# Digit counting moved into setup by nibble one-hots, and a new calendar for the sort, the clears and the sums

## What was changed

Setup: the edge lists are loaded first, and part of the weights are loaded by the scalar engine's queue. DVE splits each key into four nibbles and makes 16-wide one-hots; TensorE multiplies the high-nibble one-hots by the low-nibble ones (25 products for each digit, eight tiles at a time), DVE keeps the diagonal blocks and adds them, and one matmul for each digit spreads the 256 counts to all partitions. Node stage: the 256-wide counting is gone; `first_places()` runs ahead of the first tile; pass 1 starts at tile 1, pass 2 at 111, the tables at 221, the sums at 223 with 14 edge tiles in ten node tiles instead of 16; the same cleared bytes go out in 19 stores over 19 rounds instead of 15.

```diff
+        CLEARS = 19
+                for to, vec in ((tmp_i[:, 0, :], src), (tmp_i[:, 1, :], dst), (ew[:, :], edge_weight)):
+                    sp.dma_start(to[:, 0:EC], vec[0:P * EC].rearrange("(p t) -> p t", p=P)).then_inc(key_sem, 16)
...
             def _(act):
+                def load(dst_, src_):
+                    act.dma_start(dst_, src_).then_inc(edge_sem, 16)
...
-                dve.wait_ge(in_sem, loaded)
+                dve.wait_ge(key_sem, 96)
+                for n in range(4):
+                    st.done(v.tensor_single_scalar(nib_i[:, n, :], tmp_i[:, 0, :], 4 * n, ALU.arith_shift_right))
...
+                for n in range(4):
+                    v.tensor_tensor(oh4[:, n, :, :], nib[:, n, :].unsqueeze(2).to_broadcast([P, ET, 16]),
+                                    iota_d[:, 0:16].unsqueeze(1).to_broadcast([P, ET, 16]), ALU.is_equal)\
+                        .then_inc(planes_ready, 1)
...
+                for d in range(2):
+                    pe.wait_ge(planes_ready, 2 * d + 2)
+                    for t in range(0, ET, 8):
+                        m = 16 * min(8, ET - t)
+                        ins = t_.matmul(bank[4 + d][0:m, 0:m],
+                                        oh4[:, 2 * d + 1, t:t + m // 16, :].rearrange("p t a -> p (t a)"),
+                                        oh4[:, 2 * d, t:t + m // 16, :].rearrange("p t a -> p (t a)"),
+                                        start=t == 0, stop=t + 8 >= ET, skip_group_check=True)
+                    ins.then_inc(nibbles_counted, 1)
+                for d in range(2):
+                    pe.wait_ge(spread_ready, d + 1)
+                    t_.matmul(bank[6][:, d * DIG:(d + 1) * DIG], one_row[:, 0:P],
+                              spread_counts[:, d, :, :].rearrange("p a b -> p (a b)"), start=True, stop=True)\
+                        .then_inc(counted, 1)
...
-        CNT, FIRST, SORT1, SORT2, TABLES, SUMS, FIX = 0, 43, 45, 149, 251, 253, 382
-        PER = {CNT: 4 * CR, SUMS: RS // 2}
+        SORT1, SORT2, TABLES, SUMS, FIX = 1, 111, 221, 223, 382
+        PER = {SUMS: 7}
...
-                    sp.dma_start(c_main[:, bass.ds(j * ZT, ZT), 0, :],
-                                 zero_row[:, :].unsqueeze(1).to_broadcast([P, ZT, U])).then_inc(c_zeroed, 16)
+                    lo, hi = j * NT // CLEARS, (j + 1) * NT // CLEARS
+                    sp.dma_start(c_main[:, lo:hi, 0, :],
+                                 zero_row[:, :].unsqueeze(1).to_broadcast([P, hi - lo, U])).then_inc(c_zeroed, 16)
...
-                def count_tile(t, q):
-                    if after(t, CR):
-                        dve.wait_ge(oh_used, t - (CR - 1))
-                    for d in range(2):
-                        ins = v.tensor_scalar(oh[:, q, d * DIG:(d + 1) * DIG], iota_d[:, :],
-                                              dig[:, d, bass.ds(t, 1)], None, ALU.is_equal)
-                    ins.then_inc(oh_ready, 1)
...
-                    if now < FIRST:
-                        for t in tiles_of(now, CNT):
-                            if t < ET:
-                                count_tile(t, t % CR)
-                    if now == FIRST:
-                        first_places()
...
+                first_places()
                 hround = [0]
```

More of the change, by code:

```diff
@@ L180, in build @@
         down_back = sb("down_back", [P, P], F16)
-        in_sem = sem("inputs_loaded")
+        in_sem, key_sem, edge_sem = sem("inputs_loaded"), sem("keys_loaded"), sem("edge_weights_loaded")
         const_ready = sem("const_ready")
@@ L186, in build @@
         c_zeroed = sem("c_zeroed")
-        ZT = 26
-        assert NT % ZT == 0
+        CLEARS = 19
+        nib_i = tmp("nib_i", [P, 4, ET], I32)
+        nib = tmp("nib", [P, 4, ET], F16)
+        oh4 = tmp("oh4", [P, 4, ET, 16], F16)
+        own_block = tmp("own_block", [P, 8])
+        own_high = tmp("own_high", [P, 16])
+        blocks = tmp("blocks", [P, 2, 8, 16])
+        counts = tmp("counts", [P, 2, 16])
+        spread_counts = tmp("spread_counts", [P, 2, 16, 16])
+        planes_ready, nibbles_counted, spread_ready, counted = (sem(n) for n in (
+            "planes_ready nibbles_counted spread_ready counted").split())
         dve1 = sem("dve1")
@@ L202, in load @@
                     n[0] += 1
+                for to, vec in ((tmp_i[:, 0, :], src), (tmp_i[:, 1, :], dst), (ew[:, :], edge_weight)):
+                    sp.dma_start(to[:, 0:EC], vec[0:P * EC].rearrange("(p t) -> p t", p=P)).then_inc(key_sem, 16)
+                load(nv[:, 0:NT], node_vec[0:P * NT].rearrange("(p t) -> p t", p=P))
                 sp.wait_ge(const_ready, 1)
[L205 to L211, removed]
+                for to, vec in ((tmp_i[:, 0, :], src), (tmp_i[:, 1, :], dst), (ew[:, :], edge_weight)):
+                    sp.dma_start(to[0:ER, EC:ET], vec[P * EC:E].unsqueeze(1)).then_inc(key_sem, 16)
                 load(nv[:, NT:NT + 1], node_vec[N - P:N].unsqueeze(1))
@@ L217, in _ @@
                 load(w_nb[:, :, 256:384], W_nb.rearrange("(c k) m -> k c m", k=P))
[L218 to L234, removed]
                 load(bias_all[:, 0:256], b_mean.partition_broadcast(P))
@@ L245, in _ @@
                 hop = Steps(pool, pool_hop)
-                hop.done(g.memset(ew[:, :], 0.0))
+                hop.done(g.memset(ew[:, EC:ET], 0.0))
+                hop.done(g.memset(tmp_i[:, 0, EC:ET], N))
+                hop.done(g.memset(tmp_i[:, 1, EC:ET], 0))
                 hop.done(g.memset(zero_row[:, :], 0.0))
-                hop.done(g.iota(tmp_i[:, 0, :], pattern=[[0, ET]], base=N, channel_multiplier=0))
-                hop.done(g.iota(tmp_i[:, 1, :], pattern=[[0, ET]], base=0, channel_multiplier=0))
                 hop.wait()
@@ L270, in _ @@
                 st = Steps(act, act1)
+                m = [0]
+                def load(dst_, src_):
+                    act.dma_start(dst_, src_).then_inc(edge_sem, 16)
+                    m[0] += 1
+                for c in range(2):
+                    load(w1f[:, c, :].rearrange("k (h m) -> k h m", h=HEADS),
+                         W1[:, c * P:(c + 1) * P, :].rearrange("h k m -> k h m"))
+                with nc.allow_non_contiguous_dma(reason="1024 biases, once"):
+                    for h in range(HEADS):
+                        load(b1c[:, 2 * h:2 * h + 2], b1[h].rearrange("(c p) -> p c", p=P))
+                for h in range(HEADS):
+                    load(w2f[:, 2 * h:2 * h + 2, :], W2[h].rearrange("(c k) m -> k c m", k=P))
+                load(a1f[:, :, :], A1[:, 0:P, :].rearrange("h k m -> k h m"))
+                for h in range(HEADS):
+                    load(a1e[:, h * ATT:(h + 1) * ATT], A1[h, P, :].partition_broadcast(P))
+                    load(a2b[:, h * ATT:(h + 1) * ATT], A2[h, :, 0].partition_broadcast(P))
+                    load(ab1b[:, h * ATT:(h + 1) * ATT], ab1[h].partition_broadcast(P))
+                with nc.allow_non_contiguous_dma(reason="512 biases, once"):
+                    for s in range(2):
+                        load(b2c[s * FEAT:(s + 1) * FEAT, :], b2.rearrange("h f -> f h"))
+                load(ab2b[:, :], ab2.rearrange("h a -> (h a)").partition_broadcast(P))
+                edge_loaded = 16 * m[0]
                 act.wait_ge(in_sem, loaded)
@@ L275, in _ @@
                     st.done(nc.scalar.activation(gates[:, :, k], gates[:, :, 2], ACT.Copy, bias=1.0, scale=-1.0))
+                act.wait_ge(edge_sem, edge_loaded)
                 st.done(nc.scalar.activation(w1h[:, :, :], w1f[:, :, :], ACT.Copy))
@@ L285, in _ @@
                 st = Steps(dve, dve1)
-                dve.wait_ge(in_sem, loaded)
-                dve.wait_ge(const_ready, 2)
-                st.done(v.tensor_copy(rec[:, :, 0], tmp_i[:, 0, :]))
-                st.done(v.tensor_copy(rec[:, :, 1], tmp_i[:, 1, :]))
-                st.done(v.tensor_copy(rec[:, :, 2], ew[:, :]))
+                dve.wait_ge(key_sem, 96)
+                for n in range(4):
+                    st.done(v.tensor_single_scalar(nib_i[:, n, :], tmp_i[:, 0, :], 4 * n, ALU.arith_shift_right))
@@ new lines, in _ @@
+                st.done(v.tensor_copy(rec[:, :, 0], tmp_i[:, 0, :]))
+                st.wait()
+                st.done(v.tensor_single_scalar(nib_i[:, :, :], nib_i[:, :, :], 15, ALU.bitwise_and))
+                st.done(v.tensor_copy(rec[:, :, 1], tmp_i[:, 1, :]))
+                st.wait()
+                st.done(v.tensor_copy(nib[:, :, :], nib_i[:, :, :]))
+                st.done(v.tensor_copy(rec[:, :, 2], ew[:, :]))
+                st.wait()
+                dve.wait_ge(const_ready, 2)
@@ new lines, in _ @@
+                for n in range(4):
+                    v.tensor_tensor(oh4[:, n, :, :], nib[:, n, :].unsqueeze(2).to_broadcast([P, ET, 16]),
+                                    iota_d[:, 0:16].unsqueeze(1).to_broadcast([P, ET, 16]), ALU.is_equal)\
+                        .then_inc(planes_ready, 1)
```

(50 more changed lines are left out.)

## What the kernel has to compute

```python
neighbor_sum = segment_sum(x[dst], src, N);  deg = maximum(segment_sum(1, src, N), 1)
mean_neighbor = neighbor_sum / deg
h_mean = (x + mean_neighbor) * 0.5 @ W_mean + b_mean
h_concat = concat(x @ W_ego + b_ego, mean_neighbor @ W_nb + b_nb)
x = layernorm(x + (1 - gate) * h_mean + gate * h_concat)          # gate = sigmoid(node_vec)
# per head: feats = relu(x @ W1 + b1) @ W2 + b2
# e = leaky_relu(relu([feats[src], feats[dst], w] @ A1 + ab1) @ A2 + ab2);  w = exp(e - max(e))
# h = segment_sum(w * feats[dst], src) / (segment_sum(w, src) + 1e-10)
x = layernorm(x + concat(h of 4 heads))
```

## Baseline

| what | value |
|---|---|
| time, median of 3 | 3448.78 us |
| profiled execution: its time / its span | 3449.07 / 3447.4 us |
| busy share PE / DVE / ACT / POOL | 90 / 78 / 54 / 51 % |
| mean granted clock of TensorE | 0.974 |
| first work of DVE in setup (it waits for the last load, `bias_all`) | 35.0 us |
| scatters of pass 1, first to last start | 205.0 to 479.2 us |
| scatters of pass 2, first to last start | 503.7 to 750.1 us |
| index tables, last instruction starts | 767.0 us |
| transpose at node tile 382, after the sums (L1089) | 1288.2 us |

### One profiled run, no edit

One profiled execution on the slowest core, in us unless ns is written; L12 is line 12 of the kernel. 1 busy time (PEld: TensorE's weight loads), 2 busy tenths in 40 slices (PEclk: granted clock), 3 DMA queues, 4 the chain that ended last, 5 costly groups with the idle time before them and its releaser, 6 DMA issues. The chain is left out here.

```text
span 3447.4 us, 58164 instructions
## 1 busy us (share of the span) xinstructions
PE 3118.5 (90%) x15903; PEld 2162.8 (63%) x15903; DVE 2705.1 (78%) x9307; ACT 1865.0 (54%) x4206; POOL 1770.4 (51%) x1691
## 2 busy tenths in 40 slices
PE   4988889959999994999999999999999999995775
PEld 2455557636655552777777777777777777773432
DVE  4989979965544553888888888888888888877997
ACT  2456657746666663444445444454444454443886
POOL 0046657767777764444444444444444444411776
PEclk9999999989999996999999999999999999998998
DMA  5899996646666664333333333333333333313986
GB/s 155 289 330 346 349 318 202 203 133 224 224 217 223 224 216 143 124 122 109 116 122 116 119 110 117 122 116 118 109 120 120 117 115 111 121 64 109 281 265 192
DMA packets 289035, 597.13 MB, mean 173 GB/s; under 512 B 41262, under 2 KB 198746, under 8 KB 288886
## 3 DMA queue, kind: packets, MB, share of 16 engines
q1 hardware_dynamic: 212774, 362.51, 31.8%
q0 software_dynamic: 75744, 232.45, 21.0%
q10 hardware_dynamic: 368, 0.52, 0.0%
HBM read 287.39 MB, written 322.05 MB: 177 GB/s over the span
## 5 line engine op out<-in xcount | busy, mean ns | idle before, releaser
L1172 POOL TENSOR_TENSOR u_hc<-u_hc 128x1536 f32<-128x1536 f32 x98 | 270.3, 2758 | 758.8 <-DVE u_h L1282 735.0
L983 PE MATMUL bank<-w_node,xT 128*128 128x384 f32 x1564 | 577.6, 495 | 36.6 <-ACT bank L570 36.6
L1224 ACT ACTIVATE hidT<-bank,b1c 128x512 f32<-128x512 f32 x392 | 268.3, 684 | 535.1 <-PE bank L1394 534.9
L1394 PE MATMUL bank<-xh,w1h 128*128 128x512 f32 x1568 | 537.8, 424 | 18.3 <-DVE xl L1311 14.4
L1394 PE MATMUL bank<-xh,w1l 128*128 128x512 f32 x1568 | 493.9, 396 | 0.0
L1394 PE MATMUL bank<-xl,w1h 128*128 128x512 f32 x1568 | 493.5, 396 | 0.0
L1305 DVE TENSOR_SCALAR hidT<-bank,b1c 128x512 f32<-128x512 f32 x392 | 294.4, 751 | 202.4 <-PE bank L1394 199.2
L570 ACT ACTIVATE bank<-bias_all 128x512 f32<-128x512 f32 x391 | 234.4, 600 | 349.8 <-DVE H L682 349.1
L983 PEld LDWEIGHTS bank<-w_node,xT 128*128 128x128 f32 x1564 | 283.2, 194 | 181.1 <-ACT bank L570 39.8
L1408 PE MATMUL bank<-hidT,w2f 128*64 128x256 f32 x3136 | 381.7, 385 | 0.9 <-issue 0.9
L1320 DVE STREAM_TRANSPOSE feat<-catT 32x256 f32<-32x256 f32 x784 | 342.6, 437 | 17.1 <-ACT catT L1233 3.0
(11 more groups left out here) (270 smaller groups left out, 6413.5 us busy)
## 6 DMA issues: line engine op xcount, KB each, us to landing
hc_tab<-H SPq DMA_DIRECT2D x78, 960.0 KB
hc_tab<-zero_row SPq DMA_DIRECT2D x15, 4992.0 KB
er<-edge_tab SPq DMA_DIRECT2D x98, 512.0 KB
X<-in_x SPq DMA_DIRECT2D x78, 640.0 KB
out_x<-O SPq DMA_DIRECT2D x78, 640.0 KB, 3.2
edge_tab<-u_x SPq DMA_DIRECT2D x98, 256.0 KB, 2.2
edge_tab<-feat SPq DMA_DIRECT2D x98, 256.0 KB, 2.2
u_hc<-hc_tab,u_idx POOLq DMA_INDIRECT x392, 4.4
```

What stands on the lines that cost most here:

```text
L983: ins = t_.matmul(p[:, 0:384], xT[t // 2 % XR][:, t % 2, c * P:(c + 1) * P], w_node[:, c, :], start=False, stop=c == 1, skip_group_check=True)
L1172: g.tensor_tensor(c, c, u_hc[s][:, :, MULT:MULT + 3].unsqueeze(3).to_broadcast([P, 4, 3, P]), ALU.mult).then_inc(u_scaled, 1)
L1224: a.activation(hidT[m][:, :], bank[2 + m % 2][:, :], ACT.Relu, bias=b1c[:, m:m + 1])\
L1394: ins = t_.matmul(bank[2 + m % 2][:, :], w[:, c, m * P:(m + 1) * P], xx[s][:, c, :], start=n == 0, stop=n == 5)
```

## Expected

DMA, DVE or PE was taken to limit each part of the node stage; pass 2 ending at 591 us, sums from 622 plus 581 us gave 1203 instead of 1305. About 103 us saved: 3345 us, between 3312 and 3388.

## Measured

Run time went down by 3.4%.

The changed kernel takes 3333.93 us (median of 8 runs, 3329.9 to 3338.91); the kernel before, measured with it, took 3449.97 us. The ratio is 0.9664, 95% interval 0.9653 to 0.9674: 116 us saved. The profiled execution has a span of 3330.9 us.

What follows compares the result with a forecast made beforehand.

Steps and rivals of the forecast that it cites:

- 42 tiles of counting gone: Node stage: 42 tiles at 3.1 us, in which only counting is done beside the node work, disappear.
- the nibble counting hides in setup: Setup: nibble counting should fit where DVE idles for 35 us; node stage still starts at 52 us, plus 5.
- about 2.6 us for a node tile in pass 1: Pass 1: DVE's 2.5 us of work per tile holds it at about 2.6 us; tile 111 comes at 350 us.
- tiles of 2.5 us up to 190: Tiles 111 to 190 still carry clears, 2.5 us each, to 548 us; pass 2 ends at 591, sums start about 622.
- The reason given for pass 2: Pass 2: without clears, 2.27 us per node tile with PE (TensorE) at 197 of 200 us.
- 168 node and 196 edge tiles at 1.6 us of TensorE each: Sums: 1.6 us for a tile of either kind, 581 us in all; stage ends at 1203 us instead of 1305.
- the wait for the tables around 750 us goes: Behind pass 2: the wait disappears, since the gap before the tables grows from 4 to 12 tiles.
- a few us back from the corrections behind the sums: End of node stage: corrections now done before the last tiles return a few us; about 103 us saved in total.
- The strongest way to slower: Tiles stay 2.8 us to 209, sums 4.17 us per node tile, setup 15 us longer: 3460 us; slower 0.03.

## Afterwards

### Why the prediction came out right

The forecast was 3345 us, 104 us saved, in a range of 3312 to 3388 us; measured were 3333.9 us. 116 us were saved.

The main cause: the two sorting passes, the tables and the sums are one chain of indirect transfers (gathers and scatters issued by GpSimd), which leave at best every 1.26 us. Counting the digits on node tiles 0 to 42 held back its start. The chain started at 205.0 us before and starts at 56.7 us now, and at 1092 us it is about as long as it was (1081). What the 148 us earlier start is worth depends on how many node tiles are left over behind the chain, and the other parts of the change reduce these or shorten the chain. In steps: with the nibble counting alone and the old calendar the kernel took 3416.8 us (32 saved); with the same calendar 44 tiles ahead 3382.7 us (34 more); with 14 edge tiles in ten node tiles, 19 clears and longer gaps as well 3333.9 us (49 more). Taking these back one at a time from the changed kernel cost, by the ratios, 27 us for 16 edge tiles in ten, 19 us for 15 clears, and 3 us, within the intervals, for the old short gaps between the stages; together 49 us.

The forecast did not speak of this chain. It added up node tiles, each at the pace of the engine that it took for the limit. For the part ahead of the sort the two come to the same: its 42 tiles of counting gone are the earlier start of the chain. For pass 2 and the sums it had the wrong limit, and the time came out near partly because errors of opposite sign met, as the points show.

Point by point:

- Forecast: the nibble counting hides in setup, and the stage starts at 52 us plus 5 for the first places (the table of where each digit's first record goes). It hides, and the start was taken 11 us too late: the first node tile came at 46.3 us, with the first places already behind it. The vector engine, which had stood idle until 35.0 us, now begins once the keys are in, spends 13.4 us on the four one-hot planes, and begins the remaining constants at 31.8 us.
- Forecast: about 2.6 us for a node tile in pass 1, tile 111 at 350 us. The pace was right: 2.63 us a tile up to tile 111, with the vector engine busy 250 of 264 us in the pass. Tile 111 came at 338.0 us, 12 us before the forecast, because the stage had started that much earlier; the first scatter of pass 2 went out at 346.7.
- Forecast: tiles of 2.5 us up to 190, where the clears end, and 2.27 us from there to tile 209, so that pass 2 ends at 591 us and the sums start at 622. The node tiles took 2.62 and 2.39 us, 252 us from tile 111 to 209 instead of 241. This used up the 12 us of the earlier start, so that tile 209 came at 590.0 us, near the forecast by luck. The last scatter started at 601.5 us, the first gather at 626.6. The reason given for pass 2 (DMA engines, then TensorE) was not the whole one: each node tile carries two scatters, which need 2.52 us of GpSimd, more than the 2.27 us; they went out 1.31 us apart on average.
- Forecast: 168 node and 196 edge tiles at 1.6 us of TensorE each, 581 us, so that the stage ends at 1203. This is the term that was mis-sized. From 626 us to the last node tile at 1187.2 it took 561 us for the 168 node tiles left and the 196 edge tiles, 1.54 us for a tile: 20 us less than forecast. The 1.6 us had been read from a stretch in which TensorE was busy 434 of 450 us, and the missing 16 us were taken for part of its cost. They were waits for GpSimd: with 16 edge tiles in ten node tiles and every second scatter of the sums left out, TensorE was busy 450 of 450 us and the kernel took 3336.8 us instead of 3359.0 with all of them; with 14 in ten a tile of either kind takes 1.52 us (450 / (124 + 172)). So the change of mix was worth 25 us by itself, where the forecast gave it nothing.
- Forecast: the wait for the tables around 750 us goes, since the gap behind pass 2 grows from 4 to 12 tiles. It halves: 17 us pass between the two node tiles around the tables (608.7 to 625.9), where it was 33 us (734.3 to 767.7). But the runs can tell no gain from it: with the old short gaps alone put back the kernel took 3340 us, level with the changed one within the intervals.
- Forecast: a few us back from the corrections behind the sums. None: from node tile 382 to the last one it took 17.6 us before (1288.2 to 1305.8) and 18.4 us now (1168.8 to 1187.2).
- The strongest way to slower was: latencies set 2.8 us for a node tile in the passes and 4.17 us in the sums. The 2.8 us did not stay (2.63 us). The 4.17 us were indeed not TensorE's, but GpSimd's for 16 edge tiles in ten; with 14 in ten it has less to issue for each node tile (3.63 us, 450 / 124), so the price did not stay.

### What to carry to other kernels

Where several engines go through a common calendar, look for the one whose work is a chain from first to last, here transfers issued by GpSimd, and ask of each change how much earlier that chain starts or how much shorter it gets. Here work saved beside it paid only through that, and node tiles left over behind it gave part of the gain back. Read an engine's limit from its time between two back-to-back instructions, not from its busy share: 76% was full here. And when two limits are close (GpSimd per edge tile, TensorE per tile of any kind), a small change of the mix, 14 in ten instead of 16, can fill both.

### What the runs showed of the hardware that was not expected

An indirect transfer of 128 rows costs GpSimd nearly the same whatever its rows carry: 0.96 us (median) for scatters of 16 bytes a row, 0.97 us for gathers of 1 KB a row, 1.02 us for scatters of 1.5 KB a row, each with 0.30 us to the next. By these durations the 784 transfers of the chain make up about 1000 of its 1092 us (an estimate), and their number weighs far more than their bytes. No run changed the bytes of a transfer alone.
